# Weighting the experts' inner values by rows sent through DRAM, and U's blocks by DMA, in a fused delta-rule and MoE block

### What is the reference?

```python
# attention part, on the layer-normed x: 16 heads of 8
k, q, v = short_conv(x @ Wk.T + bk, conv_k), ...            # 4 taps; v through silu
k, q = k / (norm(k) + 1e-6), q / (norm(q) + 1e-6); b = beta * k; v = beta * v
def step(W_t, W_avg, chunk):
    Ui = inv(I + tril(Bi @ Ki.T, -1)) @ (Vi - Bi @ W_t)
    W_new = W_t + Ki.T @ Ui
    W_avg_new = coef1 * W_avg + coef2 * W_t + Ki.T @ (Ui * w_i)
    O = Qi @ W_avg * a + Qi @ W_t * c + T_mat * (Qi @ Ki.T) @ Ui
x = x + (rmsnorm(O) * rms_w) @ Wout.T + bout
# FFN part, on the layer-normed x: 8 experts of 176, top 2, and a shared one of 352
w = softmax(x @ gate_w.T) masked to the top 2
h = silu(x @ gate_e.T) * (x @ up_e.T)                       # per expert e
out = sum_e w[:, e] * (h_e @ down_e.T) + sigmoid(x @ sg.T) * shared(x)
x = x + out
```

### What was edited?

The top-2 mixing weights are transposed on TensorE (`weights`), copied by ScalarE, written to DRAM, and each row is read back, repeated over 64 partitions, into `mixrow`; GpSimd multiplies the block of inner values by it (`weigh`). The down product of all 15 blocks then accumulates in one PSUM bank (`down`), the paired blocks in one matmul instead of two, and VectorE adds bank and residual (`add_ffn`). U is written to DRAM between zeros that were written there once, and four DMAs per chunk read it back as the masked blocks `UX`; the selection matmuls and VectorE's masking go. ScalarE makes `KX` and `QX` (`blocks`), GpSimd keeps `QZ`. The matmul with the negative identity becomes a transpose, with the sign moved into `Wout`. Gate and up use one PSUM bank each; before, three banks took turns. All of SyncE's loads, stores and new transfers follow the same static list, whose places are all new.

```diff
 TensorE
+            def down(n, p):
+                if p == 0:
+                    pe.wait_ge(ffn_act, made(n, "weights", 0, "act"))
+                pe.wait_ge(weighted, done(n.at(FB, EACH * p + EACH - 1)))
+                for c in range(EACH * p, EACH * p + EACH):
+                    for j in range(NJ):
+                        mm = pe.matmul(ps_f[2][:, j * D:(j + 1) * D], hid[:, c, j * P:(j + 1) * P], wdown[:, c, :],
+                                       start=c + j == 0, stop=c == FB - 1, skip_group_check=True)
...
+                elif name == "weights":
+                    pe.wait_ge(mix_ready, done(n.at(1)))
+                    for j in range(NJ):
+                        mm = pe.transpose(bank[0:E + 1, j * P:(j + 1) * P], mixw[:, j, :], ident)
...
-                mm = pe.matmul(ps_a[:, 0:P], X[:, v, 0, j, :], minus_ident, start=True, stop=fresh,
-                               skip_group_check=True)
+                mm = pe.transpose(ps_a[:, 0:P], X[:, v, 0, j, :], ident)
...
-            def replicate(n, j):
-                pe.wait_ge(u_summed, done(n.at(2 * NJ, 2 * j)))
-                pe.wait_ge(s_sb, done(n.at(NJ, j)))
-                for b in range(GB):
-                    mm = pe.matmul(ps_b[:, b * P:(b + 1) * P], repsel[:, b, :], UF[:, :], start=True, stop=True)
...
             def outputs(n, s, v, j):
-                pe.wait_ge(ux_sb, done(n.at(NJ, j)))
+                pe.wait_ge(s_sb, done(n.at(NJ, j)))
+                pe.wait_ge(q_staged, done(n.at(NJ, j)))
+                pe.wait_ge(ux_in[j % 2], landed(n, j, 64))
 SyncE
+            def keep_u(n, j):
+                sp.wait_ge(u_summed, done(n.at(2 * NJ, 2 * j)))
...
+                sp.dma_start(u_rows[j % 2].rearrange("p (a c) -> p a c", a=4)[:, :, 0:CT],
+                             UF[:, j % 2, :].rearrange("p (a c) -> p a c", a=4)).then_inc(u_out[j % 2], 16)
+            def spread_u(n, j):
+                sp.wait_ge(u_out[j % 2], landed(n, j))
+                sp.wait_ge(o_ps, done(n.at(NJ, j - 2)))
+                rows = u_rows[j % 2].rearrange("(b s) c -> s b c", b=GB)
+                for a in range(4):
+                    sp.dma_start(UX[CT * a:CT * (a + 1), j % 2],
+                                 rows[:, :, (P - CT) * a:(P - CT) * a + P]).then_inc(ux_in[j % 2], 16)
+            def fill(n, u, k):
+                sp.wait_ge(mix_out, n.at(16, 32))
+                sp.wait_ge(weighted, done(n.at(FB, k - SPREAD)))
+                for r, e in zip(REST, experts(k)):
+                    sp.dma_start(mixrow[r:r + P // 2, k % SPREAD, :],
+                                 rows[u, e:e + 1].to_broadcast([P // 2, NJ * P])).then_inc(row_in[k % SPREAD], 16)
 ScalarE
+            def blocks(n, u, j):
+                for h in range(4):
+                    r = slice(32 * h, 32 * h + 32)
+                    act.copy(KX[r, j % 2, :, h, :], Kj[r])
+                    ins = act.activation(QX[:, j % 2, :, h, :], Qj, ACT.Copy, scale=headmask[:, CT * h:CT * h + 1])
...
-                    for e in range(4 * part, min(4 * part + 4, E + 1)):
-                        ins = act.activation(wsum[:, j % 2, e, :], bank[:, (e % 4) * D:(e % 4 + 1) * D], ACT.Copy,
-                                             scale=mixw[:, j, e:e + 1])
 VectorE
-                dve.tensor_tensor(UX[:, :, :], ps_b[:, :].rearrange("p (b d) -> p b d", b=GB), over(diagmask, 1, GB),
-                                  ALU.mult).then_inc(ux_sb, 1)
+            def add_ffn(n, u):
+                dve.wait_ge(down_ps, done(n.at(DOWNS, DOWNS - 1)))
+                dve.tensor_tensor(x1[:, u], ps_f[2][:, :].rearrange("p (j d) -> p j d", j=NJ), x1[:, u],
+                                  ALU.add).then_inc(y_ready, 1)
 GpSimd
-                for b in range(GB):
-                    pool.tensor_tensor(KX[:, s, b], ...)
-                    pool.tensor_tensor(QX[:, s, b], ...)
+            def weigh(n, k):
+                pool.wait_ge(ffn_dve, made(n, "up", k, "dve"))
+                pool.wait_ge(row_in[k % SPREAD], weight_rows(n, k))
+                pool.tensor_tensor(hid[:, k, :], hid[:, k, :], mixrow[:, k % SPREAD, :], ALU.mult).then_inc(weighted, 1)
-            def combine(n, u, j):      # the five additions of L1114 to L1118
```

More of the change, by code:

```diff
@@ L30 @@
 REST = (0, 64)
+SPREAD = 5
+ROUTED = 5
+DOWNS = 5
 GCOLS = 480
@@ L54, in emptied, with made, experts, weight_rows @@
     return done(n.at(per(PREP, "act"), turn(PREP, q)))
+PAD = 4 * P
+def made(n, name, k, who):
+    return done(n.at(per(FFN, who), turn(FFN, AT[name, k])))
+def experts(k):
+    return (k, k) if k < E else (2 * (k - E), 2 * (k - E) + 1) if k < FB - 3 else (E, E)
+def weight_rows(n, k):
+    return n.at(FB // SPREAD * 32, (k // SPREAD + 1) * 32)
+def landed(n, j, each=16):
+    return n.at(NJ // 2 * each, (j // 2 + 1) * each + 16)
 class Step:
@@ L73 @@
     FFN += [("gate", _k, "act"), ("up", _k, "dve")]
-for _t in range(NJ):
-    FFN += [("down", 3 * _t + _q, "act") for _q in range(3)]
+    if _k == ROUTED:
+        FFN += [("weights", 0, "act")]
 FFN_BANKS = 3
+EACH = FB // DOWNS
+BANK = [{"x2T": 1, "logitsT": 0, "logits": 1, "gate": 0, "up": 1}.get(x[0], 2) for x in FFN]
+AT = {x[:2]: q for q, x in enumerate(FFN)}
 PREP = [("xT", "dve"), ("k", "act"), ("q", "act"), ("v", "act"), ("beta", "act"), ("norms", "act"), ("kscale", "dve"),
@@ L119 @@
[L119 to L127, removed]
+        osquare=(402,),
+        ffn=(456, 459, 465, 466, 474, 478, 480, 482, 486, 490, 495, 498, 502, 508, 509, 510, 517, 527, 528, 532, 535,
+        540, 543, 545, 549, 566, 582, 587, 591, 593, 604, 606, 620, 630),
+        osum=(404,),
@@ new lines @@
+        solve=(132, 136, 142, 154, 155, 158, 161, 170, 172, 174, 175, 183, 190, 196, 200, 205, 210, 214, 216, 217,
+        219, 220, 223, 226, 231, 232, 236, 238, 239, 242),
+        weigh=(553, 555, 558, 562, 567, 569, 584, 595, 599, 608, 617, 626, 636, 656, 664),
+        down=(588, 609, 637, 642, 676),
+        stage=(208, 227, 363, 378),
+        onorm=(410,),
+        fill=(523, 525, 539, 551, 559, 565, 571, 578, 586, 590, 597, 613, 635, 639, 649),
+        Z=(272, 314, 369, 413),
+        oT=(414,),
@@ new lines @@
+        xout=(422,),
+        load=(21,),
+        ln1=(24,),
+        xn1=(28,),
+        carry=(29,),
+        blocks=(181, 241, 313, 367),
+        prep=(42, 44, 51, 56, 62, 77, 94, 97, 111, 119, 131, 135, 140, 144, 146, 148),
+        u0=(244, 269, 306, 346),
+        ln2=(447,),
+        w0=(248, 275, 311, 360),
+        xn2=(450,),
+        S=(250, 299, 328, 380),
+        u1=(251, 282, 323, 379),
+        usum=(253, 267, 317, 374),
+        w1=(256, 296, 335, 399),
+        conv=(58, 60, 65, 70),
@@ L128 @@
+        keys=(192, 260, 292, 340),
+        rep=(268, 283, 321, 388),
+        spread=(270, 303, 353, 395),
+        mix=(75,),
+        cross=(79, 85, 86, 89, 90, 101, 103, 104, 114, 117, 118, 124, 128, 129, 150),
+        inverse=(83,),
+        O=(288, 310, 372, 400),
+        route=(494,),
+        store=(702,),
 )
@@ L154, in steps @@
         body(Step(0, c), c, at(c))
-    with eng.Fori(SEGS, STEPS - 1, SEGS) as t:
+    with eng.Fori(SEGS, STEPS - SEGS + 1, SEGS) as t:
         for s in range(SEGS):
@@ L207, in delta_rule_moe_block @@
         rmsw, wout, bout = (cut(w_all, WEIGHTS, n) for n in ("rmsw", "wout", "bout"))
[L209 removed]
+        wdown = w_all[:, sum(WEIGHTS.values()) - WEIGHTS["down"]:].rearrange("p (k d) -> p k d", d=D)
         w_high = ctx.enter_context(nc.sbuf_tensor("w_high", [P, sum(SPLIT.values())], F32R))
@@ L279, in delta_rule_moe_block @@
         hid = sb("hid", FB, NJ * P)
-        wsum = sb("wsum", 2, E + 1, D)
+        mixT = sb("mixT", NJ * P)
+        mixrow = sb("mixrow", SPREAD, NJ * P)
+        rows = nc.dram_tensor("mix_rows", (2, E + 1, NJ * P), F32).ap()
         whole = hid.rearrange("p k t -> p (k t)")[:, 0:sum(SPLIT.values())]
@@ L286, in delta_rule_moe_block @@
         y_out = [sem(f"y_out{u}") for u in range(2)]
+        u_out = [sem(f"u_out{k}") for k in range(2)]
+        ux_in = [sem(f"ux_in{k}") for k in range(2)]
+        row_in = [sem(f"row_in{k}") for k in range(SPREAD)]
+        mix_out = sem("mix_out")
+        zeroed = sem("zeroed")
+        u_rows = nc.dram_tensor("u_rows", (2, P, PAD), F32).ap()
         split_in, w_high_in, weights_split = sem("split_in"), sem("w_high_in"), sem("weights_split")
@@ L297, in delta_rule_moe_block @@
             count(n, "dve") for n in ("carried", "var_ready", "xn_ready", "xT_low", "conv_done", "inverse_ready", "units", "solved"))
[L298 to L301, removed]
+        s_sb, w_sb, z_sb, o_summed, o_normed, x1_ready = (
+            count(n, "dve") for n in ("s_sb", "w_sb", "z_sb", "o_summed", "o_normed", "x1_ready"))
@@ L303, in delta_rule_moe_block @@
+        var2_ready, x2n_ready, ffn_dve, logits_off, mix_ready, y_ready = (
+            count(n, "dve") for n in ("var2_ready", "x2n_ready", "ffn_dve", "logits_off", "mix_ready", "y_ready"))
```

(137 more changed lines are left out.)

99 lines of the change are left out of this document (35 added, 64 removed).

### What did one profiled run look like?

How to read it: one execution, slowest core, us unless ns; L and a number is a source line. 1 busy time by engine, 2 the same in 40 slices (tenths; PEclk the granted TensorE clock), 3 DMA queues, 4 the chain that set the end, 5 groups by cost and what they waited for, 6 DMA issues and landing times.

```text
span 1470.2 us, 44281 instructions
## 1 busy us (share of the span) xinstructions
PE 1311.3 (89%) x16560; PEld 993.9 (68%) x16560; DVE 1149.2 (78%) x2202; ACT 768.1 (52%) x1829; POOL 860.9 (59%) x1332
## 2 busy tenths in 40 slices
PE   2537699999999999999999999999999999999987
PEld 1123568677776868677686867777686777768776
DVE  4475879798897979798797979888797988977542
ACT  3223355656465555656465565645555565645354
POOL 0417366574756757474676657475674747567233
PEclk9998699999999999999999999999999999999999
DMA  3000000000000000000000000000000000000000
GB/s 155 0 8 2 1 2 2 16 2 17 2 17 2 17 2 2 16 3 19 2 16 2 2 16 2 17 2 19 2 16 2 2 17 2 10 2 9 2 8 8
DMA packets 5409, 16.28 MB, mean 11 GB/s; under 512 B 576, under 2 KB 576, under 8 KB 4800
## 3 DMA queue, kind: packets, MB, share of 16 engines
q1 hardware_dynamic: 5184, 13.28, 2.5%
HBM read 9.09 MB, written 4.19 MB: 9 GB/s over the span
## 4 chain that ended last, share of the span: by engine, by line
PE 39%; DVE 31%; issue 19%; ACT 6%; POOL 3%; DVEq 1%; ACTq 0%; POOLq 0%
DVE X L890 9%; DVE tmp L888 8%; PE ps_prep L432 6%; PE ps_f L393 6%; PE ps_f L395 4%; PE ps_f L394 4%; DVE cv L853 3%; PE ps_b L491 2%; PE ps_f L563 2%; PE ps_prep L427 2%; PE ps_f L564 2%; DVE xn L820 2%; DVE x2n L820 2%; DVE hid L997 2%; PE ps_w L476 1%
## 5 line engine op out<-in xcount | busy, mean ns | idle before, releaser
L997 DVE TENSOR_TENSOR hid<-silu,ps_f 128x512 f32<-128x512 f32 x240 | 164.2, 685 | 123.8 <-PE ps_f L395 96.8
L1105 POOL TENSOR_TENSOR UF<-Uh 128x128 f32<-128x128 f32 x64 | 36.8, 575 | 379.0 <-ACT Uh L682 379.0
L393 PE MATMUL ps_f<-x2T_high,w_low 128*128 128x512 f32 (+1 forms) x496 | 239.4, 483 | 16.6 <-DVE hid L997 13.4
L735 ACT ACTIVATE silu<-ps_f 128x512 f32<-128x512 f32 x240 | 141.3, 594 | 201.0 <-PE ps_f L395 141.8
L729 ACT ACTIVATE wsum<-ps_f,mixw 128x128 f32<-128x128 f32 x576 | 163.1, 369 | 126.7 <-PE ps_f L564 126.6
L890 DVE TENSOR_TENSOR X<-X,tmp 128x960 f32<-128x960 f32 (+14 forms) x240 | 203.1, 846 | 9.3 <-issue 4.7
L888 DVE TENSOR_TENSOR tmp<-G,X 128x960 f32<-128x960 f32 (+14 forms) x240 | 191.3, 797 | 21.3 <-POOL G L1086 13.2
L563 PE MATMUL ps_f<-w_all,hid 128*128 128x128 f32 x1024 | 200.3, 277 | 1.5 <-DVE hid L997 0.9
L564 PE MATMUL ps_f<-w_all,hid 128*128 128x128 f32 x1024 | 198.8, 276 | 0.0
L394 PE MATMUL ps_f<-x2T_low,w_high 128*128 128x512 f32 (+1 forms) x496 | 197.1, 397 | 0.0
L395 PE MATMUL ps_f<-x2T_high,w_high 128*128 128x512 f32 (+1 forms) x496 | 196.7, 397 | 0.0
(11 more groups left out here) (130 smaller groups left out, 2572.3 us busy)
## 6 DMA issues: line engine op xcount, KB each, us to landing
xin<-in_x SPq DMA_DIRECT2D x16, 256.0 KB, 2.7
out_y<-x SPq DMA_DIRECT2D x16, 256.0 KB, 2.1
hid<-in_split SPq DMA_DIRECT2D x1, 1925.0 KB, 12.6
w_all<-in_weights SPq DMA_DIRECT2D x1, 1352.5 KB, 8.4
c_all<-in_consts SPq DMA_DIRECT2D x1, 1243.0 KB, 5.4
hid<-in_split SPq DMA_DIRECT2D x1, 256.0 KB, 5.6
```

The costliest lines, as they stand in the source:

```text
L393: pe.matmul(o, lhs[1], rhs[0], start=True, stop=False)
L997: dve.tensor_tensor(hid[:, k, :], silu[:, k % 2, :], bank[:, :], ALU.mult).then_inc(ffn_dve, 1)
```

### How long did it take before?

| | value |
|---|---|
| time, median of 3 | 1476.15 us |
| the profiled execution's own time / its span | 1472.02 us / 1470.2 us |
| mean granted TensorE clock, share of full speed | 0.981 |
| TensorE (PE) busy | 1311.3 us (89%) |
| VectorE (DVE) busy | 1149.2 us (78%) |
| GpSimd (POOL) busy | 860.9 us (59%) |
| ScalarE (ACT) busy | 768.1 us (52%) |
| chain that ended last | PE 39%, DVE 31%, issue 19%, ACT 6%, POOL 3% |
| GpSimd, `KX` and `QX` (L1096, L1097) | 167.3 + 153.2 us |
| GpSimd, adding `wsum` (L1114 to L1118) | 86.1 + 50.6 + 35.3 + 34.0 + 31.2 us |
| GpSimd, one 128x512 addition (L1114) | 1346 ns |
| ScalarE, scaling into `wsum` (L729) | 163.1 us |
| ScalarE, one 32x128 copy (L674) / one 128x128 scaling (L729) | 255 / 369 ns |

### What was expected?

The prediction took TensorE to bound the middle of the kernel, with VectorE nearly level after the change. It took off 180 us and gave back about 50 us for waits: 1476 - 130 = 1346 us, range 1275 to 1440 us.

### What happened to the run time?

The edit cost 2.5% of the run time.

The changed kernel takes 1513.41 us (median of 4 runs, 1512.66 to 1515.07) beside 1476.49 us for the kernel before: a ratio of 1.0249, 95% interval 1.0231 to 1.0267. It is slower by 37 us. The profiled execution has a span of 1513.3 us, before 1470.2 us.

What follows compares the result with a forecast made beforehand.

Steps and rivals of the forecast that it cites:

- the multiplications at 320 us: On GpSimd: 240 new multiplications by the mixing weights at about 1.3 us, 320 us, with no cost counted on VectorE.
- TensorE bounds the middle, so work taken from it counts nearly in full.: Window from 400 to 800 us: TensorE busy 380 of 400 us, so its savings count until VectorE becomes the limit.
- TensorE loses 180 us.: TensorE's busy time over the whole kernel: from 1311 to about 1130 us.
- priced at 0.187 us each: Down products on TensorE: 454 us for 2,432 instructions; 1,920 would take 358 us, saving 95 us.
- The transpose: On TensorE, replacing the negative-identity matmul: half the instructions, saving about 25 of 55 us.
- VectorE goes from 1149 to 1116 us.: VectorE's busy time: loses 43.7 us of masking, gains 16 additions of about 0.68 us, 11 us.
- GpSimd doesn't become a limit.: GpSimd drops 320 us of spreading and 237 us of adding, gains 320 us of multiplications, and doesn't become a limit.
- ScalarE, counted as even: ScalarE drops 163 us and gains copies and scalings of about 160 us, so doesn't become a limit.
- U's round trip may be exposed for 3.5 us a chunk, which gives 1520 us.: TensorE waiting at `outputs` in 64 chunks: 224 us added to 1296 us; strongest way to end slower (slower: chance 0.11).

### Why the prediction failed

The main cause of the slower time is GpSimd's new work. Its 240 multiplications of the inner values by the mixing weights run beside VectorE's solve of the triangular systems, and the two slow each other. The prediction counted the multiplications at 320 us of GpSimd's own time and at nothing on VectorE; this is the term that failed, and it is worth 91 us. With the multiplications cut to 8 of 512 columns the kernel took 1421.9 instead of 1513.4 us, faster than before. With the multiplications at full size but nobody waiting for their result it took 1512.2 us. Both kept the row transfers and the order of the down products. So neither of these nor the wait for the weighted values was the cost.

The solve's 480 instructions took 394.4 us before, 427.1 us after, and 341.5 us with the small multiplications. In the kernel before, too, GpSimd's work had lengthened the solve: with that work cut it took 340.9 us. So the change took some 53 us of lengthening away and put 86 us in its place: 33 us more, where the kernel lost 37 us. That the cost comes by the lengthened solve, and not by GpSimd's other items held up behind the multiplications, is read from the waits: cutting the multiplications shortened the solve by 86 us and the other engines' waits for GpSimd by 17 us. No run moved the multiplications away from the solve at full size.

- **"TensorE bounds the middle, so work taken from it counts nearly in full."** This step failed too. TensorE was busy 380 of 400 us, but a step has two halves: in the first TensorE alone is full, and in the second, with the solve, VectorE as well (39.9 of 41.65 us, TensorE 39.4). The down products, over half of the forecast saving, stood in the second half. With 64 of 152 down instructions a step left out of the kernel before, TensorE was busy 72 us less and the kernel took 12 us less. With the solve shortened in that kernel by 54 us, by cutting GpSimd's work, it took 41 us less and TensorE was busy 390 of 400 us. So VectorE's solve came first and TensorE was a second limit close behind; the busy share didn't show it.
- **"TensorE loses 180 us."** It lost 76 us. The down products were priced at 0.187 us each from the busy times of three lines, 200.3, 198.8 and 54.8 us; two of these lines alternate and overlap, so their busy times count the same stretches twice. Together the three were busy 290.8 us, not 454. In the chain of waits their instructions start 0.11 us apart, and 512 fewer are worth 57 us instead of 95. The transpose saved 17.5 us instead of 25 (55.4 to 37.9 us). The rest goes along with the clock, granted at 0.942 of full speed on average instead of 0.981, while TensorE's idle time rose from 159 to 278 us; no run took that apart.
- **"VectorE goes from 1149 to 1116 us."** It went to 1118 us, but by luck: the solve gained 33 us, and the normalizing of `xn` and `x2n` lost 35 us (40.6 + 31.2 to 18.8 + 18.0 us), on top of the mask that went and the addition that came.
- **"GpSimd doesn't become a limit."** It is busy 723 us, less than before, and the waits for it are 61 us in all. But a multiplication took 1.67 us instead of the 1.3 us forecast, and its main price is paid on VectorE. ScalarE, counted as even, gained 48 us (768 to 817 us); whether that costs time was not tried.
- **"U's round trip may be exposed for 3.5 us a chunk, which gives 1520 us."** It wasn't: TensorE's `outputs` waited 6.1 us in all for that DMA. That the kernel came out near 1520 us is chance. With the small multiplications this wait was 28.9 us, so it is hidden only while something else is slower.
- **Not foreseen: the loop.** Each of the two backward branches cost about 10 us, where before such a step took 2 to 3 us more than the others. As straight code the changed kernel took 1487.8 us, 26 us less, and still more than the kernel before.
- **Not foreseen: the start.** The first step's `xT_low` begins at 21.8 us instead of 13.9 us; before it stand more weight transfers and the zeros written to DRAM for U. No run took this apart.

The profiled executions differ by 43 us (spans of 1513.3 and 1470.2 us): the start's 8 us, some 16 us at the two turns (95.5 against 85.3 us, less the 2 us that a turn cost before, twice), and the remaining 19 us in the other steps, most of which take 1 to 2 us longer.

How much of the change's cost lies in the loss of a PSUM bank stays open. In the kernel before, two banks instead of three cost 40 us; in the changed kernel TensorE waited 43 us for VectorE to empty a gate or up bank, but with the multiplications cut only 1.3 us.

### What carries over to other kernels?

An engine that is 95% busy is not thereby the limit: split a step into stretches, see which engine is full in each, and ask in which of them the work to be removed stands. Where two are full at once, as here, leave some work of each out and time it. Before work is put on GpSimd, look at what VectorE does at that time: here instructions that read two SBUF tiles on both engines lengthened each other, and those that read PSUM did not. Price a matmul by the distance between starts in the chain of waits, not by a group's busy time where two lines alternate.

### What did the runs show of the hardware?

Beside GpSimd's 128x512 multiplications, VectorE's 128x832 product of two SBUF tiles took 1.99 us, and the multiplications came 1.98 us apart. With the multiplications cut, the same product took 1.03 us, and a multiplication with no such neighbour took 1.27 us (timeline of the changed kernel at 675.42 us):

```profile
380.68 1.03 DVE L1000 TENSOR_TENSOR tmp<-G,X 128x832 f32<-128x832 f32 x1
```

```profile
675.42 1.27 POOL L1222 TENSOR_TENSOR hid<-hid,mixrow 128x512 f32<-128x512 f32 x1 [2.26 <-DMA mixrow<-mix_rows]
```

The first row is of the run with small multiplications, the second of the changed kernel. Run side by side, the pair takes 1.99 us, little less than one after the other (1.03 + 1.27 = 2.30 us). Over the whole trace of the changed kernel, the 61 multiplications with no instruction of the solve beside them took 1.29 us in the median, and the 42 that had one beside them for over 80% of their time 2.07 us. A multiplication over 8 columns shows the waiting most plainly. Beside `hid`, which reads PSUM, it took 0.20 us; started 0.03 us after the 1.03 us product above, it took 1.06 us and ended 0.06 us behind it:

```profile
379.19 0.20 POOL L1222 TENSOR_TENSOR hid<-hid,mixrow 128x8 f32<-128x8 f32 x1 [1.43 <-DMA mixrow<-mix_rows]
380.71 1.06 POOL L1222 TENSOR_TENSOR hid<-hid,mixrow 128x8 f32<-128x8 f32 x1 [1.32 <-DMA mixrow<-mix_rows]
```

The Trainium skill (SBUF — State Buffer, section "Who interferes with whom") states that a VectorE instruction with two SBUF inputs contends with a GpSimd instruction that reads SBUF, and that one with at most one SBUF input (outside two modes that use both ports) does not. These traces agree in kind: `hid`, with one input in PSUM, took 0.68 or 0.69 us in the mean of every run. The page calls the shared port pair an exclusive lock; the 8 columns that took 1.06 us fit that, and the 1.99 us are somewhat less than the full sum.

At the backward branch of the loop TensorE stood still for 8.57 us, and as straight code the kernel no longer had the two long steps. In the kernel before, a turn added only 2 to 3 us. The Trainium skill (Runtime: NRT & Kernel Launch, section "Instruction fetch mechanics") states that a taken branch to a place outside the two pages held makes the engine wait for a fetch by DMA. The trace agrees as far as it goes: between 672 and 681 us it has six instruction transfers by DMA, but no row shows that TensorE waited for one of them. That the gap grew because TensorE, VectorE and ScalarE now branch within 0.3 us of each other (672.2 to 672.4 us; before 660.2 to 663.2 us), or because the row transfers are in flight, was not tried.
